# Set-up of a graph kernel in two blocks, with seven groups gathered under the second, and one-hot rows by four comparisons

## What was changed

Set-up becomes two blocks. The first projects and stores only `xl`, and loads the gather's indices and most constants from ScalarE's queue. The second projects `xr`, splits it in place in PSUM (GpSimd no longer takes part) and derives the other tables, while GpSimd issues the gathers of groups 0 to 6 into the attention ring, which now lives outside both stages. The attention accumulator is zeroed in the first block, the scaling of the convolution weights moves to the node update, and nobody waits for the later weights in set-up. In the convolution the one-hot rows of a group come from four VectorE comparisons with a scalar operand in place of one with two tensor operands. The diff, cut:

```diff
+EARLY = 7
+class Ring:
+    def __init__(self, nc, ctx, q):
+        self.idx = ctx.enter_context(nc.sbuf_tensor("ring_idx", [P, 2, B * TG], I32))
+        self.rows = ctx.enter_context(nc.sbuf_tensor("ring_rows", [P, SPAN, TG, D], F32))
...
+    def gather(self, pool, k):
+        s, j, _ = place(k)
+        b = k.slot(SPAN)
+        if j == 0:
+            pool.wait_ge(self.idx_loaded[s.slot(2)], s.uses(2, 16))
+            pool.sem_inc(self.pool_turn, 1)
+        for t in range(TG):
+            pool.indirect_dma_start(self.rows[:, b, t, :], None, self.q["xl"][:, :], ...).then_inc(self.gathered[b], 16)
...
+        with nc.Block() as block:          # first block
+            @block.sync
+            def _(sp):
+                (loads of W_l, xT in 5 chunks, b_l)
+                for n in range(BATCHES):
+                    sp.wait_ge(rows_ready, n + 1)
+                    sp.dma_start(nodes("xl", n), rows[:, n % SLOTS, :, :]).then_inc(xl_stored[n % SLOTS], 16)
+                for b in range(SLOTS):
+                    sp.wait_ge(xl_stored[b], 16 * len(range(b, BATCHES, SLOTS)))
+            @block.tensor
+            def _(pe):
+                pe.wait_ge(weights_loaded, 32)
+                for n in range(BATCHES):
...
+                        last = nc.tensor.matmul(proj[:, n % 8, t * D:(t + 1) * D], sb["xT"][...], sb["W_l"][:, :], start=True, stop=True)
+            @block.scalar
+            def _(act):
+                act.dma_start(lines[:, :], q["dst_lines"]).then_inc(lines_loaded, 16)
+                act.dma_start(group_base[:, :], q["group_base"]).then_inc(lines_loaded, 16)
+                ring.load(act, Step(0), Step(0), SIZES[0])
+                ring.load(act, Step(1), Step(SIZES[0]), SIZES[1])
+                for to, of in consts:
+                    act.dma_start(to, of).then_inc(consts_loaded, 16)
+            @block.vector
+            def _(dve):
+                dve.memset(acc[:, :, :, :], 0.0)
...
+                dve.wait_ge(lines_loaded, 32)
+                dve.tensor_tensor(rel_lines[:, 0, :, :], ends, bc(group_base[:, :], 2, P), ALU.subtract).then_inc(rel_ready, 1)
+                dve.wait_ge(weights_loaded, 32)
+                for n in range(BATCHES):
...
+                    nc.vector.tensor_tensor(rows[:, n % SLOTS, :, :], proj[:, n % 8, :]..., bc(sb["b_l"][:, :], 1, NB), ALU.add).then_inc(rows_ready, 1)
+                (limit_sb: is_equal, then scaled)
+        with nc.Block() as block:          # second block
+            @block.sync
+            def _(sp):
+                (stores rel_group, rel_tile, limit)
+                for n in range(BATCHES):
+                    sp.wait_ge(parts_ready, n + 1)
+                    sp.dma_start(nodes("xr_parts", n), parts[:, n % SLOTS, ...]).then_inc(parts_stored[n % SLOTS], 16)
+                for to, of in later:
+                    sp.dma_start(to, of).then_inc(ring.later_loaded, 16)
+                (waits for parts_stored, limits_stored, rel_stored)
+            @block.gpsimd
+            def _(pool):
+                for k in range(EARLY):
+                    ring.gather(pool, Step(k))
+            @block.tensor
+            def _(pe):
+                pe.wait_ge(consts_loaded, 16 * len(consts))
+                for n in range(BATCHES):
+                    at_least(pe, parts_ready, n - 7)
+                    nc.tensor.matmul(proj[:, n % 8, :], ones_row[:, :], b_r_row[:, :], start=True, stop=False)
+                    (four matmuls with W_r on top)
+            @block.scalar
+            def _(act):
+                (parts 0 and 1 of each batch, read from PSUM)
+            @block.vector
+            def _(dve):
+                (rel_tile; per batch: here - part 0 in PSUM, then part 2 = here - part 1)
+                (then the constants as before: positions, csel, dsel, keep, pass_on)
...
 def attention(...)
-            load_idx(Step(0), Step(0), SIZES[0])
-            load_idx(Step(1), Step(SIZES[0]), SIZES[1])
...
-                if not live(0):
+                if not live(0) or (isinstance(k.i, int) and k.at < EARLY):
                     return
...
-            dve.memset(acc[:, :, :, :], 0.0).then_inc(zeroed, 1)
-            dve.wait_ge(zeroed, 8)
+            dve.wait_ge(zeroed, 7)
...
 def convolution(...)
-                        nc.vector.tensor_tensor(onehot[:, g.slot(2), :, :], bc(sb["iota"][:, :], 1, TG),
-                                                bc(sb["dst_pos"][:, bass.ds(g.index(TG), TG)], 2, P), ALU.is_equal).then_inc(onehot_ready, 1)
+                        for t in range(TG):
+                            last = nc.vector.tensor_scalar(onehot[:, g.slot(2), t, :], sb["iota"][:, :], sb["dst_pos"][:, bass.ds(g.index(TG, t), 1)], None, ALU.is_equal)
+                        last.then_inc(onehot_ready, 1)
```

More of the change, by code:

```diff
@@ L111, with load @@
 ROWS = H * B
+EARLY = 7
+LATER = 11
+class Ring:
+    def __init__(self, nc, ctx, q):
+        self.q = q
+        self.idx = ctx.enter_context(nc.sbuf_tensor("ring_idx", [P, 2, B * TG], I32))
+        self.rows = ctx.enter_context(nc.sbuf_tensor("ring_rows", [P, SPAN, TG, D], F32))
+        self.idx_loaded = [ctx.enter_context(nc.semaphore(f"ring_idx_loaded{b}")) for b in range(2)]
+        self.gathered = [ctx.enter_context(nc.semaphore(f"ring_gathered{b}")) for b in range(SPAN)]
+        self.pool_turn = ctx.enter_context(nc.semaphore("ring_pool_turn"))
+        self.later_loaded = ctx.enter_context(nc.semaphore("ring_later_loaded"))
+    def load(self, eng, s, first, n):
+        eng.dma_start(self.idx[:, s.slot(2), 0:n * TG], self.q["src_tiles"][:, bass.ds(first.index(TG), n * TG)]).then_inc(self.idx_loaded[s.slot(2)], 16)
+    def gather(self, pool, k):
[5 more added lines that the diff above has]
+        for t in range(TG):
+            pool.indirect_dma_start(self.rows[:, b, t, :], None, self.q["xl"][:, :],
+                                    bass.IndirectOffsetOnAxis(ap=self.idx[:, s.slot(2), j * TG + t:j * TG + t + 1], axis=0)
+                                    ).then_inc(self.gathered[b], 16)
 def place(g):
@@ L139, in bc, with set_up @@
     return ap.broadcast_to(shape)
-def set_up(nc, sb, q, out):
+def set_up(nc, sb, q, out, acc, ring):
     with ExitStack() as ctx:
@@ L146, in tile @@
             return ctx.enter_context(nc.sbuf_tensor("set_" + name, shape, dt))
+        used = []
         def sem(name):
[L149 to L165, removed]
+            used.append(ctx.enter_context(nc.semaphore("set_" + name)))
+            return used[-1]
+        BN = NB * P
+        CHUNKS = [0, 1, 4, 7, 10, BATCHES]
+        SLOTS = 4
+        rows = tile("rows", [P, SLOTS, NB, D])
+        parts = tile("parts", [P, SLOTS, NB, PARTS, D], BF16)
+        proj = ctx.enter_context(nc.psum_tensor("set_proj", [P, 8, BN], F32))
+        b_r_row, ones_row = tile("b_r_row", [1, BN]), tile("ones_row", [1, P])
+        dst_tiles, base_all = sb["dst_pos"][:, :].bitcast(I32), sb["keep"][:, :].bitcast(I32)
         limit_sb, last_limit = tile("limit_sb", [LINES, TL * P]), tile("last_limit", [1, 1])
@@ L174, in set_up @@
-        selects = sem("selects")
+        x_loaded = [sem(f"x_loaded{c}") for c in range(len(CHUNKS) - 1)]
+        weights_loaded, lines_loaded, consts_loaded = sem("weights_loaded"), sem("lines_loaded"), sem("consts_loaded")
+        masks, chain, selects = sem("masks"), sem("chain"), sem("selects")
+        xl_projected, rows_ready, xr_projected = sem("xl_projected"), sem("rows_ready"), sem("xr_projected")
+        high_ready, rest_ready, mid_ready, parts_ready = sem("high_ready"), sem("rest_ready"), sem("mid_ready"), sem("parts_ready")
@@ L175, in set_up, with nodes @@
+        xl_stored = [sem(f"xl_stored{b}") for b in range(SLOTS)]
+        parts_stored = [sem(f"parts_stored{b}") for b in range(SLOTS)]
         limits_ready, limits_stored, rel_ready, rel_stored = sem("limits_ready"), sem("limits_stored"), sem("rel_ready"), sem("rel_stored")
-        block = ctx.enter_context(nc.Block())
-        def nodes(table, k):
-            return q[table][bass.ds(k.index(NB * P), NB * P), :].rearrange("(t p) f -> p t f", p=P)
+        def nodes(table, n):
+            return q[table][n * BN:(n + 1) * BN, :].rearrange("(t p) f -> p t f", p=P)
@@ L181, in in_each @@
+        ends = lines[:, 1:].rearrange("p (t e) -> p t e", e=P)
         def in_each(name):
             return q[name].rearrange("(a n) -> a n", a=1).partition_broadcast(P).rearrange("p a n -> p (a n)")
[L185 to L194, removed]
+        consts = [(dst_tiles[:, :], q["dst_tiles"]),
+                  (base_all[:, :], q["dst_tiles"][0:1, :].partition_broadcast(P).rearrange("p a n -> p (a n)")),
+                  (sb["tile_base"][:, :], q["dst_tiles"][0:1, :]),
+                  (last_all[:, :], q["dst_tiles"][P - 1:P, :].partition_broadcast(H).rearrange("p a n -> p (a n)")),
+                  (att_col[:, :], q["L0_gnn_att"].rearrange("h o -> (h o)").rearrange("(p a) -> p a", a=1)),
```

(84 more changed lines are left out.)

172 lines of the change are left out of this document (71 added, 101 removed).

## What the kernel has to compute

```python
# layer 0: attention
xl = (x @ W_l + b_l).reshape(-1, H, O)
xr = (x @ W_r + b_r).reshape(-1, H, O)
ee = (edge_attr_128 @ W_e).reshape(-1, H, O)
m = leaky_relu(xl[src] + xr[dst] + ee, 0.2)
logits = einsum('eho,ho->eh', m, att)
alpha = softmax of logits over the edges of one dst
out = segment_sum(xl[src] * alpha[:, :, None], dst) + b_att
h = layer_norm(x + out); x = layer_norm(x + layer_norm(h + ffn(h)))
# layer 1: convolution
feat, self_ = x @ W_feat, x @ W_self
w = radial network (two gelu layers) of edge_attr_8 @ Wp        # per edge
mid = products of w, feat[src] and edge_attr_4                  # per edge, 256 wide
conv = segment_sum(mid, dst) @ W_conv
return layer_norm(x + c * self_ + s * conv)
```

## The kernel as it stood

| what | value |
|---|---|
| median of three runs | 4474.43 us (4471.45 to 4476.56) |
| the profiled execution: its own time, its span | 4473.23 us, 4471.5 us |
| PE, PEld busy | 3348.5 us (75%), 2243.1 us (50%) |
| DVE, ACT, POOL busy | 2992.6 us (67%), 1713.6 us (38%), 3234.3 us (72%) |
| mean granted TensorE clock | 0.965 |
| DMA in 30 to 40, 40 to 50 and 50 to 60 us | 310, 304 and 250 GB/s |
| DMA in 60 to 65, 65 to 70, 70 to 75 and 75 to 80 us | 83, 104, 109 and 69 GB/s |
| last gather of attention, first and last gather of the convolution | start at 2098.98, 2355.15 and 4398.55 us |
| at the end of set-up, SyncE waits for `limit<-set_last_limit` | 16.4 us, once |

### Its profile

How to read it: one execution, slowest core, us unless ns; L and a number is a source line. 1 busy time by engine, 2 the same in 40 slices (tenths; PEclk the granted TensorE clock), 3 DMA queues, 4 the chain that set the end, 5 groups by cost and what they waited for, 6 DMA issues and landing times. The chain is left out here.

```text
span 4471.5 us, 82704 instructions
## 1 busy us (share of the span) xinstructions
PE 3348.5 (75%) x14817; PEld 2243.1 (50%) x14817; DVE 2992.6 (67%) x8163; ACT 1713.6 (38%) x5037; POOL 3234.3 (72%) x3353
## 2 busy tenths in 40 slices
PE   3777777777777777777777777777777777778776
PEld 2344444444444444444555555555555555555555
DVE  5455555555555555555787777777777777777776
ACT  1254555555555555555432222322222222222222
POOL 3777777777777777775557777777777777777773
PEclk7899999999999999999898999999999999999998
DMA  6555555555555555553012222222222222222221
GB/s 205 141 144 141 140 143 142 141 143 142 141 141 143 141 144 141 141 143 104 27 45 71 56 55 56 56 55 56 55 55 56 55 55 55 56 55 55 56 55 49
DMA packets 395184, 430.94 MB, mean 96 GB/s; under 512 B 194932, under 2 KB 286840, under 8 KB 394378
## 3 DMA queue, kind: packets, MB, share of 16 engines
q0 software_dynamic: 103168, 211.49, 18.4%
q1 hardware_dynamic: 291722, 216.84, 18.2%
HBM read 411.20 MB, written 16.78 MB: 96 GB/s over the span
## 5 line engine op out<-in xcount | busy, mean ns | idle before, releaser
L1051 POOL DMA_INDIRECT conv_rows<-feat,conv_idx x1612 | 1553.9, 964 | 513.4 <-issue 490.7
L484 POOL DMA_INDIRECT attn_xl_rows<-xl,attn_idx x1612 | 1525.9, 947 | 521.2 <-issue 486.2
L1067 PE MATMUL conv_sums_ps<-conv_vals,conv_onehot 128*128 128x256 f32 x3224 | 821.0, 399 | 444.5 <-DVE conv_vals L1160 434.6
L1067 PEld LDWEIGHTS conv_sums_ps<-conv_vals,conv_onehot 128*128 128x128 f32 x3224 | 590.1, 193 | 670.2 <-issue 590.5
L1098 ACT ACTIVATE conv_scaled<-conv_w_ps,conv_edge 128x64 f32<-128x64 f32 x1612 | 373.5, 314 | 1441.2 <-PE conv_w_ps L1074 1441.2
L687 DVE TENSOR_TENSOR attn_leaky<-attn_pre_ps,attn_fifth 128x512 f32<-128x512 f32 x403 | 277.8, 689 | 733.9 <-ACT attn_fifth L570 710.6
L526 PE MATMUL attn_pre_ps<-c_ident,attn_xl_rows 128*128 128x128 f32 x1612 | 267.8, 289 | 516.8 <-DMA attn_xl_rows<-xl,attn_idx 516.5
L570 ACT ACTIVATE attn_fifth<-attn_pre_ps 128x512 f32<-128x512 f32 x403 | 240.6, 597 | 1023.7 <-PE attn_pre_ps L526 1015.6
L526 PEld LDWEIGHTS attn_pre_ps<-c_ident,attn_xl_rows 128*128 128x128 f32 x1612 | 174.4, 142 | 796.4 <-DMA attn_xl_rows<-xl,attn_idx 787.0
L1149 DVE TENSOR_TENSOR conv_dots<-conv_rows,conv_edge 128x384 f32<-128x384 f32 x403 | 225.0, 558 | 474.6 <-DMA conv_rows<-feat,conv_idx 474.6
L575 ACT ACTIVATE attn_far<-c_iota,c_dst_pos 128x128 f32<-128x128 f32 x1612 | 510.0, 390 | 0.5
(11 more groups left out here) (164 smaller groups left out, 4372.6 us busy)
## 6 DMA issues: line engine op xcount, KB each, us to landing
c_xT<-in_attrT SPq DMA_DIRECT2D x403, 256.0 KB
attn_rel<-rel_group SPq DMA_DIRECT2D x403, 126.0 KB
attn_xl_rows<-xl,attn_idx POOLq DMA_INDIRECT x1612
conv_rows<-feat,conv_idx POOLq DMA_INDIRECT x1612
conv_radial<-in_radialT SPq DMA_DIRECT2D x806, 8.0 KB
attn_xr_win<-xr_parts SPq DMA_DIRECT2D x403, 31.5 KB
attn_limit<-limit SPq DMA_DIRECT2D x403, 16.0 KB
conv_idx<-in_src_tiles SPq DMA_DIRECT2D x403, 2.0 KB
```

What stands on the lines that cost most here:

```text
L484: pool.indirect_dma_start(xl_rows[:, b, t, :], None, q["xl"][:, :], bass.IndirectOffsetOnAxis(ap=idx[:, s.slot(2), j * TG + t:j * TG + t + ...
L1051: pool.indirect_dma_start(rows[:, k.slot(NX), t, :], None, q["feat"][:, :], bass.IndirectOffsetOnAxis(ap=idx[b][:, t:t + 1], axis=0)).then ...
L1067: last = nc.tensor.matmul(to, onehot[:, g.slot(2), t, :], vals[:, g.slot(2), t, :], start=wins > 1 or t == 0, stop=wins > 1 or t == TG - 1)
```

## Measured

About level: a run takes 0.35% less time than it did.

| | before | after |
|---|---|---|
| median (8 runs each, same chip) | 4474.06 us (4468.49 to 4480.0) | 4458.8 us (4456.12 to 4460.29) |
| ratio of the times | | 0.9965, 95% interval 0.9954 to 0.9976 |
| profiled execution, span | 4473.23 us, 4471.5 us | 4453.19 us, 4451.1 us |
| DVE busy, POOL busy | 2992.6, 3234.3 us | 3086.6, 3202.2 us |

What follows compares the result with a forecast made beforehand. GpSimd's issue of gathers was taken to bound both edge stages. Gather 28 coming 34 us earlier, less a 3 us stall, with 0 for the convolution, gave 4474 - 31 = 4443 us, 8 times in 10 between 4430 and 4458 us.

Steps and rivals of the forecast that it cites:

- The gain forecast for set-up: Set-up in two blocks: gather 28 of attention starts 34 us earlier, less 3 us for a stall, so 31 us.
- a place where nothing was counted: Convolution: its gathers were expected to gain 0 us from the shorter comparison.
- a shorter comparison buys nothing, as VectorE is idle 1.14 us in each group: Convolution: VectorE idles 1.14 us per group until rows arrive, so shortening the 0.68 us comparison counts 0.
- The rival that was named: Convolution comparisons: four from SBUF hinder GpSimd's descriptor writing, 30 ns on each of 1,612 gathers, 48 us, 4491 us; slower 0.04.
- 13 batches at about 1.8 us, the block ends near 84 us: Second block of set-up: batches, constants and 7.4 MB of stores end near 84 us, where gather 28 starts.
- 17 us of constants: Second block of set-up: some 17 us of constant work on VectorE, counted beside the 13 batches.
- an end at 40 us: First block of set-up: 31 us of transfers at roughly 300 GB/s, with start and last landing, end near 40 us.
- 34 us earlier: Attention: gather 28, first of group 7, starts near 84 us in place of about 118 us.
- at about 90 us as before: Attention's consumers start at about 90 us, since 6.07 us of zeroing is gone, and trail the gathers by seven groups.
- the stall of 3 us: Attention: the ring of 24 absorbs most of the consumers' lag; 3 us taken off while TensorE's clock is low.

## Afterwards

### Why the prediction was wrong in size and in place

The forecast was 4443 us (4430 to 4458), 31 us less than before; measured was 4458.8 us. The gain forecast for set-up did not come, and about half as much came from a place where nothing was counted. So the right direction was luck: with the new set-up but the old comparison the time stayed where it was (ratio 0.9998).

**Main cause: gathers of the convolution that VectorE's one comparison held.** The step "a shorter comparison buys nothing, as VectorE is idle 1.14 us in each group" failed. Idle time says only that VectorE is not the limit itself. GpSimd is, and the comparison stood in its way. In the kernel before, a gather of the convolution usually lasts 0.944 us; 33 gathers that began 60 to 80 ns after the one comparison of 128x512 with two tensor operands lasted 1.43 us, and 5 more were over 1.2 us. These 38, called held gathers here, cost 18.2 us over the usual time. After the change 2 are left (0.8 us), while all other gathers together cost 2.6 us more than before (16.5 against 13.9 us). The convolution's gathers so lose 14.8 us, which accounts for the 14.4 us by which first to last gather shrank (2043.4 to 2029.0 us), out of 20.4 us between the two profiled executions and 15.3 us between the medians. With the four comparisons alone, put in the kernel before, the time fell from 4494.56 to 4468.63 us, ratio 0.9946. With the comparison put back in the kernel after, it was 4493.3 us, ratio 0.9998 (0.9988 to 1.0008).

**Its mechanism.** Four comparisons of 128 columns, still with two tensor operands, put in the kernel before, gave 4470.2 us against 4494.56 us (ratio 0.9948) and 5 held gathers. So cutting the instruction is enough, and neither its kind nor VectorE's unbroken run makes the difference, as both stay the same. The traces show what does. In the kernel before (VectorE and GpSimd):

```profile
3004.49 0.28 DVE L1160 TENSOR_TENSOR conv_vals<-conv_dot,conv_w_ps 128x128 f32<-128x128 f32 x1
3004.56 0.94 POOL L1051 DMA_INDIRECT conv_rows<-feat,conv_idx  x1 [0.30 <-issue]
...
3134.10 0.28 DVE L1156 TENSOR_TENSOR conv_dot<-conv_dot,conv_dots 128x128 f32<-128x128 f32 x1
3134.16 1.04 POOL L1051 DMA_INDIRECT conv_rows<-feat,conv_idx  x1 [0.31 <-issue]
...
3135.43 0.68 DVE L1122 TENSOR_TENSOR conv_onehot<-c_iota,c_dst_pos 128x512 f32<-128x512 f32 x1
3135.50 1.43 POOL L1051 DMA_INDIRECT conv_rows<-feat,conv_idx  x1 [0.30 <-issue]
```

The second and the third gather begin while VectorE runs an instruction with both inputs in SBUF, and both end 0.82 us after the end of that instruction (3134.38 to 3135.20, 3136.11 to 3136.93). The first begins just as close behind an instruction that has one input in PSUM (`conv_w_ps`) and is not held. The same in all ten traces together:

| VectorE's instruction | begins before the gather | gathers | their mean length | from its end to theirs |
|---|---|---|---|---|
| 128x512, both inputs in SBUF (0.68 us) | 0.06 to 0.08 us | 187 | 1.43 us | 0.82 us |
| 128x384, both in SBUF (0.55 us) | 0.33 to 0.34 us | 68 | 1.03 us | 0.82 us |
| 128x128, both in SBUF (0.28 us) | 0.03 to 0.05 us | 492 | 1.06 us | 0.82 us |
| the same | 0.09 to 0.11 us | 445 | 1.00 us | 0.82 us |
| 128x128, one in PSUM (0.28 us) | 0.05 to 0.09 us | 3078 | 0.94 us | 0.73 us |

So a gather that begins under such an instruction waits for its end, and what it loses grows with what is left of it: 0.49 us under the comparison of 512 columns, 0.09 us under a piece of 128 (0.28 - 0.07 + 0.82 = 1.03 us). That is why short instructions help. Four comparisons with a scalar operand, as in the change, leave such a gather at 1.01 us; they do not keep the distance of 0.82 us, and why is open. The Trainium skill, "GPSIMD Engine Reference", section "Key points", says that GpSimd shares its SBUF interfaces with VectorE and contends with instructions that have two SBUF inputs. The trace agrees: 1.43 us under the whole comparison, 1.03 us under a short one with the same two inputs, and 0.94 us where one input lies in PSUM.

**The rival that was named had the wrong sign.** The prediction feared that four comparisons would hinder GpSimd by 30 ns on each gather of the convolution and lose 48 us. The mean gather of the convolution went from 964 to 955 ns. The place, VectorE's comparison against GpSimd's gathers, was right; the direction was not.

**Second block of set-up.** The second block projects `xr` under the first 28 gathers of attention, and gather 28, the first of group 7, waits for its end. The step "13 batches at about 1.8 us, the block ends near 84 us" failed. (From the start at 40 us its own terms, 13 x 1.8 and 17 us of constants, add up to 80 us.) A batch took 4.0 us and the block ended at about 111 us. The sum had taken the pace from VectorE and the stores and left TensorE out. The new matmul for the bias row takes 2.07 us a batch, as much as the four projections together (2.08 us), at a granted clock of 0.50, and ScalarE waited 30.8 us for TensorE. With the bias row left out, TensorE needed 1.2 us a batch and gather 28 started at 97.54 us in place of 111.98 us. Other waits came up there: 16.7 us for the first store of `xr_parts`, behind the table stores, and 11 us of constants on VectorE. With the table stores moved last as well, the batches ended at 71.5 us, but gather 28 still started at 96.54 us, as SyncE issued the loads of later weights until 94.6 us.

**First block.** It projects and stores `xl`. The estimate was an end at 40 us, it ended at about 45 us. TensorE could begin only at 20.66 us, when the bias `b_l` had landed, and VectorE stood until 28.96 us at a table computation that waited for its lines, put ahead of the first rows. What moving that would bring was not tried.

**Sum of set-up.** 34 us earlier was forecast for gather 28; 6.2 us came. Attention's consumers were to start at about 90 us as before, but TensorE's first work of attention began at 117.23 us (88.25 us before). The gathers did not feel it: from gather 28 to the last one of attention it is 1980.8 us in both kernels, so the stall of 3 us that was taken off for trailing consumers did not occur.

Of the 6.2 us, 2.9 us were lost again between the last gather of attention and the first of the convolution. This stretch takes 253.8 to 256.7 us in five traces with the old set-up (256.2 us in the first) and 257.6 to 260.7 us in five with the new (259.1 us). The loss lies in the node update, which lasts 187.3 us before and 191.4 us after, from GpSimd's first instruction in it to the start of VectorE's last; the end of attention ahead of it is 1.4 us shorter. The change clears set-up's semaphores and scales the convolution weights at the start of it, but that costs the first of its 13 batches only 0.3 us (`upd_norm_h_spread` begins 8.0 us into the update before and 8.3 us after). The seventh is as little behind (76.4 and 76.7 us); the rest comes at batches 8 to 12 (152.1 and 156.3 us for the thirteenth). What lengthens those is open.

**How much it brings differs from one occasion to the next.** The kernel before took 4474, 4495 and 4551 us on three occasions, the kernel after 4459 us on the first and 4471 us on the third. The gathers that begin 60 to 80 ns after a comparison explain this, as an estimate: 33 of them in the kernel before and 36 in the kernel after on the first occasion, 65 to 72 in the four kernels profiled on the second (none of them one of these two), 200 in the kernel after on the third. Each lasts 1.43 us under the one comparison and 1.01 to 1.02 us under the four. That makes 14 us for the first occasion (33 x 0.49 - 36 x 0.06; 14.4 us measured in the convolution), 27 to 30 us for the second (65 to 72 x 0.42; 25.9 us measured with the comparisons alone) and 82 us for the third (200 x 0.41; 79.9 us measured). The kernel before has no profile at 4495 or at 4551 us, so its own count there is not shown, and its granted clock at 4551 us was also lower (0.944 to 0.947, against 0.965 in the first profile). Why the count differs is open.

### What to carry to other kernels

Where GpSimd issues gathers back to back and so sets the pace, look at the lengths of single gathers, not at their mean: a few that are half as long again, always at the same distance from one VectorE instruction, point at that instruction. If both its inputs lie in SBUF, cutting it into shorter ones may be worth it though VectorE gets busier. Idle time of an engine says what making it faster is worth, not what it costs its neighbours. When a stage is moved under another, cost every engine of it anew, a one-row matmul and a low clock included, and look for the wait that comes next; here three lay behind one another.

### What the runs showed of the hardware

- A gather that GpSimd issues 0.03 us or more after VectorE has begun an f32 instruction with both inputs in SBUF, and before the last 0.12 us of it, ended 0.82 us after that instruction in 2570 of 2579 cases in ten traces. Its length was 1.43 us in place of 0.94 us under 512 columns, and 1.03 us under 384 columns when it began 0.33 us into them. With one input in PSUM 3078 gathers kept their 0.94 us.
- A bias row as an f32 matmul with one row of weights and 512 columns took 2.07 us, as long as four projections of 128x128x128 (2.08 us), both at a granted clock of 0.50. The 512 columns counted, not that only one row is used.
- TensorE stayed at the lower level (0.50) from 55 to 95 us although its rows show it busy for all 40.00 us. Without the bias rows the granted clock of 45 to 55 us was 0.71.
- The table stores run at a low rate. In the kernel before, in windows after SyncE had issued the last store of set-up (61.19 us):

```profile
65.00:70.00 5.00, 0.00 (x0) 0.00 (x0) 3.85 (x9) 0.00 (x0) 0.00 (x0) 0.50 0.26 104
70.00:75.00 5.00, 0.00 (x0) 0.00 (x0) 0.00 (x0) 0.00 (x0) 0.00 (x0) 0.50 0.26 109
```

  A DMA share of 0.26 is about four of the 16 DMA engines. The tables have 124 partitions, the node tables 128, and with those the rate was 310 GB/s (30 to 40 us). The Trainium skill, "DMA: Bandwidth & Descriptors", section "Why a DMA increments its semaphore by 16 and not by 1", says that a transfer is split over the largest number of engines up to 16 that divides the slowest dimension of both its sides; for 124 that is 4, and the trace agrees. No run here changed the number of partitions.
